# Row normalisation on ScalarE with a scale and a shift, and the second layer's statistics moved in the queues

**Profile.** The page is one execution under the profiler, slowest core; times in us unless marked ns, Lnnn a source line. Parts: engine busy times, 40 slices in busy tenths (PEclk is TensorE's granted clock), DMA queues, the critical chain, the costliest instruction groups (busy, mean ns, idle before and its releaser), DMA issues.

```text
span 383.5 us, 5741 instructions
## 1 busy us (share of the span) xinstructions
PE 325.3 (85%) x1658; PEld 257.6 (67%) x1658; DVE 292.9 (76%) x810; ACT 197.6 (52%) x347; POOL 236.4 (62%) x287
## 2 busy tenths in 40 slices
PE   1879659998799969998899969998799969995962
PEld 0547437877678847876688857877688858873641
DVE  2766957699678987699578977699678974896682
ACT  3786426942576426842586426942586327811402
POOL 6257423498448865598348865598448855693192
PEclk9999768999899999999699989999899989998996
DMA  7800000000000001000100000000000001000000
GB/s 230 251 1 0 2 2 0 3 0 2 27 1 2 1 0 30 1 2 0 28 2 1 2 1 27 2 1 3 27 1 2 1 0 29 0 0 3 0 27 27
DMA packets 7284, 7.06 MB, mean 18 GB/s; under 512 B 812, under 2 KB 5828, under 8 KB 7254
## 3 DMA queue, kind: packets, MB, share of 16 engines
q1 hardware_dynamic: 7254, 6.70, 5.9%
HBM read 4.60 MB, written 2.10 MB: 17 GB/s over the span
## 4 chain that ended last, share of the span: by engine, by line
PE 43%; POOL 24%; DVE 12%; issue 8%; ACT 2%; POOLq 1%; DVEq 0%; ACTq 0%
PE bank L295 39%; POOL sum L1494 8%; DVE xn L968 6%; POOL sum L1499 5%; POOL act_l L1486 4%; PE bank L305 4%; POOL sel L1504 2%; POOL rs L1439 2%; DVE prod L1198 1%; ACT act_h L679 1%; DVE st L955 1%; DVE qk L1129 1%; DVE qk_sum L1120 1%; POOL ohw L1465 0%; POOL ve L1435 0%
## 5 line engine op out<-in xcount | busy, mean ns | idle before, releaser
L1486 POOL TENSOR_TENSOR act_l<-act_c,act_h 128x512 fp32r<-128x512 f32 x64 | 83.8, 1320 | 51.8 <-ACT act_h L679 51.2
L1066 DVE TENSOR_TENSOR act_c<-act_s,bank 128x512 f32<-128x512 f32 x64 | 43.7, 683 | 26.7 <-ACT act_s L732 9.5
L732 ACT ACTIVATE act_s<-bank,vec 128x512 f32<-128x512 f32 x72 | 49.5, 687 | 24.9 <-PE bank L295 24.6
L1494 POOL TENSOR_TENSOR sum<-prod 128x512 f32<-128x512 f32 x32 | 43.3, 1353 | 16.8 <-DVE prod L1198 16.8
L679 ACT ACTIVATE act_h<-act_c 128x512 fp32r<-128x512 f32 x64 | 39.2, 623 | 18.3 <-PE bank L295 14.6
L968 DVE TENSOR_SCALAR xn<-xs,mv,rs 128x128 f32<-128x128 f32 x64 | 43.8, 743 | 5.0 <-POOL rs L1439 5.0
L295 PE MATMUL bank<-row_s,ones_s 128*128 128x512 f32 (+1 forms) x104 | 42.0, 404 | 5.8 <-ACT attT L679 4.8
L1198 DVE TENSOR_TENSOR prod<-bank,mask 128x512 f32<-128x512 f32 x64 | 42.6, 674 | 0.0
L295 PE MATMUL bank<-xh,wup_h 128*128 128x512 f32 x72 | 34.8, 483 | 0.0
L295 PE MATMUL bank<-act_h,wdn_h 128*128 128x512 f32 x72 | 30.0, 417 | 3.3 <-POOL act_l L1486 3.3
L295 PE MATMUL bank<-xl,wup_h 128*128 128x512 f32 x72 | 32.3, 449 | 0.0
(11 more groups left out here) (166 smaller groups left out, 810.5 us busy)
## 6 DMA issues: line engine op xcount, KB each, us to landing
out<-xs SPq DMA_DIRECT2D x8, 256.0 KB, 2.3
wup<-w_up SPq DMA_DIRECT2D x1, 576.0 KB, 3.9
wdn<-w_dn SPq DMA_DIRECT2D x1, 576.0 KB
wex<-w_ex SPq DMA_DIRECT2D x1, 512.0 KB
cst<-consts SPq DMA_DIRECT2D x1, 281.5 KB, 3.0
xs<-x SPq DMA_DIRECT2D x1, 256.0 KB, 2.6
wqkv<-w_qkv SPq DMA_DIRECT2D x1, 192.0 KB
wpj<-w_pj SPq DMA_DIRECT2D x1, 64.0 KB, 3.6
```

The source lines that it names most:

```text
L732: nc.scalar.activation(act_s[k][:, :], UP[k % 2][:, :], ACT.Silu, bias=vec[:, V_UP + e:V_UP + e + 1]).then_inc(s_silu, 1)
L1066: v.tensor_tensor(act_c[k % NC][:, :], act_s[k][:, :], CB[:, :], ALU.mult).then_inc(s_scaled, 1)
L1486: g.tensor_tensor(act_l[k % NR][:, :], src[:, :], act_h[k % NR][:, :].bitcast(F32), ALU.subtract).then_inc(s_act_l, 1)
L1494: g.tensor_tensor(sum4[b][:, :, :], prod[b][:, 0], prod[b][:, 1], ALU.add).then_inc(s_sum4, 1)
```

**Starting point.**

- time, median of 3 runs: 386.11 us (383.83 to 387.98)
- the profiled execution: 385.32 us, span 383.5 us
- mean granted clock of TensorE: 0.939
- TensorE (PE) busy: 325.3 us, 85% of the span
- VectorE (DVE) busy: 292.9 us, 76%
- GpSimd (POOL) busy: 236.4 us, 62%
- ScalarE (ACT) busy: 197.6 us, 52%
- chain that ended last, by engine: PE 43%, POOL 24%, DVE 12%, issue 8%, ACT 2%
- the chain's share of DVE's normalisation (xn): 6.0%

**Task.**

```python
def _layernorm(x, axis=-1, eps=1e-05):
    m = jnp.mean(x, axis=axis, keepdims=True)
    v = jnp.var(x, axis=axis, keepdims=True)
    return (x - m) / jnp.sqrt(v + eps)
...
    xn = _layernorm(x, axis=-1)
    s = _L0_attn_ref(xn, ...)           # linear attention, no softmax, one head tiled 16 times
    g = _silu(_L0_ffn_ref(xn, ...))     # 8 experts, top 2, and a shared expert
    x = x + s * g
    xn = _layernorm(x, axis=-1)
    s = _L1_attn_ref(xn, ...)           # softmax over each head's 8 columns of q and k
    g = _silu(_L1_ffn_ref(xn, ...))     # argmax of 8 experts
    x = x + s * g
```

**Modification.** The normalised tile is now made by ScalarE as x times a scale plus a shift, both one number per row. POOL makes the shift from the mean and the reciprocal root with two more operations. `xn` leaves VectorE's queue. In the second layer the statistics, the root, the normalisation, the transposes and the split stand earlier in their queues, and ScalarE's copy of the attention's transposes stands behind the copy of the normalised ones.

```diff
 # TensorE
             def l_xT(c):
                 pe.wait_ge(s_xn1, c + 1)
                 if positive(c):
-                    pe.wait_ge(s_att, c)
+                    pe.wait_ge(s_att_m, c)
...
                 a_comb(i + 1)
                 l_expert(i - 1, 6)
+                l_xT(i)
                 l_expert(i - 1, 7)
                 l_attT(i - 1)
                 l_proj(i - 1)
-                l_xT(i)
...
 # ScalarE
+            def normalise(c, s_shift, s_xT, s_xn, xn, rs, nm):
+                act.wait_ge(s_shift, c + 1)
+                if positive(c):
+                    act.wait_ge(s_xT, c)
+                for t in range(NT):
+                    last = identity(xn[:, t, :], xs[:, c, t, :], bias=nm[:, t:t + 1], scale=rs[:, t:t + 1])
+                last.then_inc(s_xn, 1)
...
                 m_silu(i, 3)
                 l_v(i - 1, 0)
+                a_norm(i + 1)
                 m_silu(i, 4)
...
                 a_sTb(i + 1)
-                l_attT(i - 1)
+                l_norm(i)
                 a_combT(i + 1)
                 l_xh(i)
+                l_attT(i - 1)
                 l_gate(i - 1)
...
 # VectorE
-            def normalise(c, s_rstd, s_xT, s_xn, xn, src, mv, rs):
-                dve.wait_ge(s_rstd, c + 1)
-                if positive(c):
-                    dve.wait_ge(s_xT, c)
-                for t in range(NT):
-                    last = v.tensor_scalar(xn[:, t, :], src(t), mv[:, t, 0:1], rs[:, t:t + 1], ALU.subtract, ALU.mult)
-                last.then_inc(s_xn, 1)
...
                 m_scale(i, 2)
-                a_norm(i + 1)
                 l_top8(i - 1)
...
                 m_x1(i)
+                l_stats(i)
                 l_ctx(i - 1)
-                l_stats(i)
+                l_aggr(i)
                 l_prod(i - 1, 5)
                 l_dinv(i - 1)
                 l_attm(i - 1)
                 l_addq(i - 1)
-                l_aggr(i)
                 l_prod(i - 1, 6)
+                l_xl(i)
                 l_prod(i - 1, 7)
-                l_norm(i)
-                l_xl(i)
                 l_sg(i - 1)
...
 # GpSimd
                 g.tensor_scalar(ve[:, :], mv[:, :, 1], EPS, 1.0, ALU.add, ALU.mult).then_inc(s_ve, 1)
...
+                g.tensor_scalar(nm[:, :], mv[:, :, 0], -1.0, 1.0, ALU.mult, ALU.mult)
                 g.tensor_tensor(rs[:, :], ve[:, :], mhalf[:, :], ALU.pow).then_inc(s_rstd, 1)
+                pool.wait_ge(s_rstd, c + 1)
+                g.tensor_tensor(nm[:, :], nm[:, :], rs[:, :], ALU.mult).then_inc(s_shift, 1)
...
                 a_comb(i + 1)
+                l_rstd(i)
                 l_sum(i - 1, 2)
-                l_rstd(i)
                 l_sum(i - 1, 3)
```

More of the change, by code:

```diff
@@ L80, in build_program @@
         xs = sb("xs", [P, B, NT, C])
-        st0, mv0, ve0, rs0 = sb("st0", [P, NT, 6]), sb("mv0", [P, NT, 2]), sb("ve0", [P, NT]), sb("rs0", [P, NT])
+        st0, mv0, ve0, rs0, nm0 = sb("st0", [P, NT, 6]), sb("mv0", [P, NT, 2]), sb("ve0", [P, NT]), sb("rs0", [P, NT]), sb("nm0", [P, NT])
         xn0 = sb("xn0", [P, NT, C])
@@ L105, in build_program @@
         g0T, pT = sb("g0T", [P, T]), sb("pT", [P, T])
-        st1, mv1, ve1, rs1 = sb("st1", [P, NT, 6]), sb("mv1", [P, NT, 2]), sb("ve1", [P, NT]), sb("rs1", [P, NT])
+        st1, mv1, ve1, rs1, nm1 = sb("st1", [P, NT, 6]), sb("mv1", [P, NT, 2]), sb("ve1", [P, NT]), sb("rs1", [P, NT]), sb("nm1", [P, NT])
         xn1 = sb("xn1", [P, NT, C])
@@ L162, in build_program @@
         s_rstd0 = sem("s_rstd0")
+        s_shift0 = sem("s_shift0")
         s_xn0 = sem("s_xn0")
@@ L211, in build_program @@
         s_rstd1 = sem("s_rstd1")
+        s_shift1 = sem("s_shift1")
         s_xn1 = sem("s_xn1")
@@ L647, in tail @@
                 l_expert(B - 2, 6)
+                l_xT(B - 1)
                 l_expert(B - 2, 7)
                 l_attT(B - 2)
-                l_xT(B - 1)
                 l_proj(B - 2)
@@ L679, in identity, with a_norm, l_norm @@
                 return nc.scalar.activation(o, i, ACT.Identity, **kw)
+            def normalise(c, s_shift, s_xT, s_xn, xn, rs, nm):
[5 more added lines that the diff above has]
+                last.then_inc(s_xn, 1)
+            def a_norm(c):
+                normalise(c, s_shift0, s_xT0, s_xn0, xn0, rs0, nm0)
+            def l_norm(c):
+                normalise(c, s_shift1, s_xT1, s_xn1, xn1, rs1, nm1)
             def a_xh(c):
@@ L814, in head @@
                 fold()
+                a_norm(0)
                 wup_high()
@@ L833, in head @@
                 m_high(0, 1)
+                a_norm(1)
                 m_high(0, 2)
@@ L848, in head @@
                 a_oh(1)
+                l_norm(0)
                 a_sTb(1)
@@ L923, in tail @@
                 l_qT(B - 2)
+                l_norm(B - 1)
+                l_xh(B - 1)
                 l_attT(B - 2)
-                l_xh(B - 1)
                 l_gate(B - 2)
@@ L984, in a_aggr @@
                 if positive(c):
-                    dve.wait_ge(s_rstd0, c)
-                    dve.wait_ge(s_xn0, c)
+                    dve.wait_ge(s_shift0, c)
                 passed()
                 aggregate(mv0, st0).then_inc(s_stats0, 1)
-            def a_norm(c):
-                normalise(c, s_rstd0, s_xT0, s_xn0, xn0, x_of(c), mv0, rs0)
             def a_xl(c):
@@ L1087, in l_aggr @@
                 if positive(c):
-                    dve.wait_ge(s_rstd1, c)
-                    dve.wait_ge(s_xn1, c)
+                    dve.wait_ge(s_shift1, c)
                 passed()
                 aggregate(mv1, st1).then_inc(s_stats1, 1)
-            def l_norm(c):
-                normalise(c, s_rstd1, s_xT1, s_xn1, xn1, x_of(c), mv1, rs1)
             def l_xl(c):
@@ L1253, in head @@
                 wpr_parts()
-                a_norm(0)
                 a_xl(0)
@@ L1268, in head @@
                 m_scale(0, 1)
-                a_norm(1)
                 m_scale(0, 2)
@@ L1290, in head @@
                 a_den(1)
-                l_norm(0)
                 l_xl(0)
@@ L1377, in tail @@
                 m_pT(B - 1)
-                l_prod(B - 2, 5)
-                l_ctx(B - 2)
                 m_x1(B - 1)
                 l_stats(B - 1)
+                l_ctx(B - 2)
+                l_aggr(B - 1)
+                l_prod(B - 2, 5)
                 l_dinv(B - 2)
-                l_aggr(B - 1)
                 l_attm(B - 2)
@@ L1386, in tail @@
                 l_addq(B - 2)
+                l_xl(B - 1)
                 l_prod(B - 2, 7)
-                l_norm(B - 1)
-                l_xl(B - 1)
                 l_sg(B - 2)
@@ L1430, in passed, with rstd @@
                 pool.sem_inc(s_pool_passed, 1)
-            def rstd(c, s_stats, s_ve, s_xn, s_rstd, mv, ve, rs):
+            def rstd(c, s_stats, s_ve, s_xn, s_rstd, s_shift, mv, ve, rs, nm):
                 pool.wait_ge(s_stats, c + 1)
@@ L1438, in rstd @@
                     pool.wait_ge(s_xn, c)
+                g.tensor_scalar(nm[:, :], mv[:, :, 0], -1.0, 1.0, ALU.mult, ALU.mult)
                 g.tensor_tensor(rs[:, :], ve[:, :], mhalf[:, :], ALU.pow).then_inc(s_rstd, 1)
+                pool.wait_ge(s_rstd, c + 1)
+                g.tensor_tensor(nm[:, :], nm[:, :], rs[:, :], ALU.mult).then_inc(s_shift, 1)
             def a_rstd(c):
-                rstd(c, s_stats0, s_ve0, s_xn0, s_rstd0, mv0, ve0, rs0)
+                rstd(c, s_stats0, s_ve0, s_xn0, s_rstd0, s_shift0, mv0, ve0, rs0, nm0)
             def l_rstd(c):
-                rstd(c, s_stats1, s_ve1, s_xn1, s_rstd1, mv1, ve1, rs1)
+                rstd(c, s_stats1, s_ve1, s_xn1, s_rstd1, s_shift1, mv1, ve1, rs1, nm1)
             def a_lsh(c):
@@ L1583, in tail @@
                 l_sum(B - 2, 1)
+                l_rstd(B - 1)
                 l_sum(B - 2, 2)
-                l_rstd(B - 1)
                 l_sum(B - 2, 3)
```

**Estimate beforehand.** TensorE was taken as nearly gapless except for a 1.95 us wait per round for the second layer's normalised tiles. Rounds -5.5, ACT's first-layer normalisation +2, drain -2.5, start +0.5 sum to -5.5 us: 381 us, range 375 to 388.

**Outcome.** Run time went up by 3.4%.

The kernel became slower: 398.27 us median (397.73 to 398.66) against 385.43 us before in the same comparison, a ratio of 1.0337 with a 95% interval of 1.0288 to 1.0387. Ratios leave out executions more than 1.5% above the fastest of their kernel; medians in us hold all. The span of the profiled execution grew from 383.5 to 396.9 us.

What follows compares the result with a forecast made beforehand.

Steps and rivals of the forecast that it cites:

- how much earlier the transposes come: End of each round, second layer: root about 3 us sooner, transposes starting near 223 instead of 227.2.
- 0.8 us gained per round on TensorE: Round end: earlier transposes, less some 4 us of work now behind them, gain 0.8 us per round, 5.5 over seven.
- The named rival: Shift holds ACT while SiLUs are due, TensorE waits for banks; rounds lose 0.8 us: 391 us; slower by over 1%: 0.18.
- the first layer's normalisation among the SiLUs: ACT's 1.1 us inside the train of SiLUs, against 0.83 us of slack, costs about 0.3 us per round, 2 in all.
- 0.83 us of slack: Spare time in the train of SiLUs, set against ACT's 1.1 us of first-layer normalisation.
- The price of 0.27 us per tile: ACT's normalisation of a 128x128 tile: 0.27 us each, 1.1 us needed in place of 2.88.
- TensorE nearly gapless elsewhere: Outside the 1.95 us wait at round end TensorE hardly idles, so VectorE's 3 us in the first layer buys little.
- the drain: End of the program: 2.80 us of normalisation and the wait before it lie on the chain; 2.5 us off.
- VectorE's free time buys little by itself: First layer's normalisation: the 3 us VectorE gets back buys little by itself, TensorE being nearly gapless there.

**Why the prediction was wrong.**

The forecast was 381 us and faster; the kernel took 398.3 us. The main cause is one swap within the change. The last expert product of the second layer was put behind the new transposes on TensorE, and its masking behind the low part of the normalised rows on VectorE. With this swap alone undone and all else of the change kept, the kernel took 381.2 us, 0.9877 of the kernel before (0.9773 to 0.9981). That this lies so near the forecast of 381 us is partly luck, since several of its terms were off.

**Right: how much earlier the transposes come.** The forecast had the reciprocal root some 3 us sooner, and the transposes some 4 us. Counted from the first layer's addition to x, the root came 2.9 us sooner (5.86 to 2.92 us) and the transposes 3.9 us (9.85 to 5.95 us).

**Where it failed: 0.8 us gained per round on TensorE.** The first up product of the next round (the first matmuls of the first layer's experts) did start 0.63 us earlier in the round that was followed (10.55 to 9.92 us after the addition). The step that failed is the next one, "0.8 us per round, 5.5 us over seven": it took the start of the next round for the gain of the round. TensorE can make two up products and then needs a bank that ACT has emptied. ACT's queue has the second layer's gate ahead of that SiLU, the gate needs POOL's last sum, and the sum needs the masked last product. By the swap the last sum moved from 6.85 to 9.64 us after the addition, ACT idled 3.58 us ahead of the gate where it had not idled before, and TensorE waited 1.76 us for the SiLU. The third up product came 13.31 us after the addition before (mean of six rounds; 13.56 us in the round that was followed, where TensorE did not wait for it but worked at a granted clock of 0.50 for 2.6 us), 13.56 us with the change, and 11.22 us with the swap undone: the swap took back all of the 2.1 us that the rest of the change gains up to this point. The rest of the round, from there to the next addition, grew from 29.0 to 29.9 us on average. There TensorE waits 6.0 us in all for SiLUs that stand behind ACT's first-layer normalisation, where it had waited 2.2 us for VectorE's tiles; with the swap undone this part is as long (30.0 us). The change thus keeps that cost and loses the gain that was to pay for it. The forecast counted the product as something that stands behind the transposes on TensorE and did not follow its result to POOL and ACT.

**The named rival was on the right engine, with another cause.** The forecast's way to slower had ACT held by the shift while SiLUs are due, at 391 us. It also named the transposes ahead of the last product, without the product's way back through POOL and ACT. Ahead of the SiLUs ACT was held mainly by the gate: in the round that was followed, the shift held it for 0.38 us in the train of SiLUs, and for 3.06 us at the end of the round, where the second layer's normalisation stands. That the shift is not the cause shows with the swap undone: ACT then waited for the shift as long in all (32.8 us against 31.7), and the loss was gone.

**Near in its sum, by luck: the first layer's normalisation among the SiLUs, 0.3 us per round.** The forecast took ACT's 1.1 us less 0.83 us of slack. Four tiles took 1.65 us and not 1.1, and TensorE waited 1.25 us there. The price of 0.27 us per tile came from a copy without scale and shift; with one number per row for each, a tile took 0.479 us. The Trainium skill, page "ScalarE: Activation LUTs", section "What ACT_TABLE_LOAD costs", gives 186 ns plus 0.833 ns per element and 93 ns for each per-row operand; for 128 elements and two operands that is an estimate of 479 ns, and the trace agrees. With the first layer's normalisation put back on VectorE the kernel took 394.9 us, 3.4 us less than the change (a ratio of 1.0216 and not 1.0337), and a wait of 0.88 us for VectorE's tiles came back. What brought the net price down to 0.35 us, in the two rounds that both kernels ran at a granted clock of 1.00 (43.70 against 43.35 us), is that wait, which the forecast had left out by calling TensorE nearly gapless elsewhere. So this term is the smaller part of the loss.

**Wrong in sign: the drain (the end of the program, behind the last round), 2.5 us off.** From the last addition of the first layer to the end it took 46.9 us and not 41.2. The second layer of the last sequence waited 3.66 us for the product of attention and gate of the sequence before, the same late gate, where it had waited 0.87 us. The clock granted over the whole stretch was 0.77 where it had been 0.89; TensorE was busy 4.7 us longer there with the same 125 matmuls and idle only 1.0 us longer, so most of the growth is the clock, and why that fell is not shown: in the kernel with ACT's normalisation and every queue in the old order it was 0.79 too, and the stretch took 42.9 us. With the swap undone that stretch took 41.5 us at 0.87, so the normalisation's gain there was not got in either order: TensorE waited 2.23 us for the context, which now stands behind the statistics, where it had waited 0.58.

**Not contradicted: VectorE's free time buys little by itself.** With both normalisations on ACT and every queue in the old order the ratio was 1.0032 (0.9971 to 1.0092). VectorE lost some 31 us of work in six rounds (206.1 to 175.1 us) and the time did not move. ACT's new work is in that figure too; no run took VectorE's work away without giving it to ACT.

**Left out: the clock.** In the six rounds TensorE's granted clock rose from 0.95 to 0.99 of full speed and its busy time fell by 5.8 us for the same work. In the round that was followed in the kernel before, the granted clock was 0.50 for 2.6 us behind the wait of 1.95 us, where matmuls of 512 columns took 0.63 us, and 1.00 a little later, where they took 0.40 us: the two levels of the clock (1.2 and 2.4 GHz). No round of the kernel before had a mean granted clock above 0.96. In the changed kernel four rounds of the six had 1.00 and two had 0.96, with waits much like those of the other four. That gain is in the measured time; by the busy time, the change would have cost more without it.

**What to carry to other kernels.**

When work is moved ahead of something in an in-order queue, follow the result of what was passed over to its last reader, on every engine, and not only the result of what was moved: here the passed product came back through VectorE, POOL and ACT as a wait on the very engine that had gained. The start of the next stage is no measure of a gain; look for the first instruction there that waits for another engine, and compare its distance from a fixed mark, over several rounds and not in one: the 13.56 us that both kernels showed in one round was set by the clock in the first and by the gate in the second. A wait of an engine that used not to wait (ACT's 25.0 us ahead of the gate, from none) points to such a place, where the shares of the chain do not name it.

**What the hardware showed beyond that.**

VectorE's normalisation of one 128x128 tile had no single price in the kernel before: 331 to 1331 ns, median 611. Four tiles beside small POOL operations took 1.17 us (median 342 ns each, at 53.1 us), four tiles started beside POOL's 128x512 subtractions 3.05 us (median 818 ns, at 105.8 us). The Trainium skill, page "GPSIMD Engine Reference", section "Key points", says that GpSimd shares its SBUF interfaces with VectorE and contends with those of its instructions that run in a two-port mode or have two SBUF inputs. The two trace readings agree with such contention; no run isolated it, and no trace shows of which kind this instruction is. On ACT the same tile took 477 to 495 ns each time.
